# Scatter-adds of routed tiles: each waits for the one of the tile ahead, in place of two in flight

## The diff under test

Ahead of the copy of its indices, each `put` but the first waits for the scatter-add of the tile directly ahead of it, which is on the other buffer and the other semaphore, in place of the one of two tiles ahead. `later(i, b, n)` is true where 2i + b is at least n (n is 1 if left out).

```diff
             def put(i, b):
 
                 j = 2 * i + b
-                if later(i, b, 2):
-                    pool.wait_ge(added[b], 16 * i)
+                if later(i, b):
+                    pool.wait_ge(added[1 - b], 16 * (i + b))
                     pool.sem_inc(passed, 1)
                 pool.tensor_copy(scur[:, b:b + 1], sidx[:, bass.ds(j, 1)]).then_inc(idx2_ok, 1)
                 pool.wait_ge(idx2_ok, j + 1)
```

## What the kernel has to compute

```python
h_expert = _swiglu(flat @ expert_in_w.T)
rows = jnp.arange(S)[:, None]
comb = jnp.zeros((S, E), flat.dtype).at[rows, disp].add(topv)
cnt = jnp.zeros((S, E), flat.dtype).at[rows, disp].add(1.0)
routed = cnt @ expert_out_bias
for e in range(E):
    routed = routed + comb[:, e:e + 1] * (h_expert @ expert_out_weight[e].T)
return (out_shared + routed).reshape(Bx, Tx, Cx)
```

## Where the time went without the edit

| what | before |
|---|---|
| median of 3 runs | 692.76 us (692.2 to 693.35) |
| the profiled execution, its own time | 692.77 us |
| its span in the trace | 691.0 us |
| PE busy | 675.6 us (98%) |
| POOL (GpSimd) busy | 201.0 us (29%) |
| `L479` POOL DMA_INDIRECT `out<-y,scur` | x27, 44.0 us, mean 1630 ns |
| `L465` POOL DMA_INDIRECT `got<-hid,gcur` | x27, 30.4 us, mean 1125 ns |
| chain that ended last, share of PE | 89% |

### One profiled run, no edit

How to read it: one execution, slowest core, us unless ns; L and a number is a source line. 1 busy time by engine, 2 the same in 40 slices (tenths; PEclk the granted TensorE clock), 3 DMA queues, 4 the chain that set the end, 5 groups by cost and what they waited for, 6 DMA issues and landing times.

```text
span 691.0 us, 12281 instructions
## 1 busy us (share of the span) xinstructions
PE 675.6 (98%) x4041; PEld 409.6 (59%) x4042; DVE 313.7 (45%) x709; ACT 296.6 (43%) x432; POOL 201.0 (29%) x218
## 2 busy tenths in 40 slices
PE   9999999999999999999999999999998999999994
PEld 4667676675556666666655555556654555555552
DVE  5898887468365553443306775523225311011110
ACT  5776565503475554545615434422106422222220
POOL 3302001059200111111212443331006754554442
PEclk9999999999999999999999999999999999999998
DMA  9610000005342232001110323135536766666653
GB/s 252 160 63 1 2 1 1 5 12 184 122 154 90 68 114 91 31 30 40 50 59 2 122 69 115 62 121 176 172 105 194 202 137 133 118 128 126 134 105 46
DMA packets 17761, 65.60 MB, mean 95 GB/s; under 512 B 2354, under 2 KB 2694, under 8 KB 13755
## 3 DMA queue, kind: packets, MB, share of 16 engines
q1 hardware_dynamic: 6929, 35.40, 16.0%
q0 software_dynamic: 7776, 21.24, 14.7%
q10 hardware_dynamic: 3018, 8.46, 3.6%
HBM read 49.80 MB, written 15.28 MB: 94 GB/s over the span
## 4 chain that ended last, share of the span: by engine, by line
PE 89%; ACT 3%; DVE 2%; POOL 2%; issue 1%; DMA 1%; POOLq 0%; ACTq 0%; DVEq 0%; SPq 0%
PE ps L1441 71%; PE ps L1617 6%; PE ps L1546 4%; PE ps L1763 3%; PE ps L1600 1%; PE ps L1667 1%; DMA got<-hid,gcur 1%; PE ps L1477 1%; ACT wslots L514 1%; PE ps L1490 1%; DMA x_sb<-x 1%; PE ps L1658 0%; DVE st L869 0%; ACT z L536 0%; ACT ft L686 0%
## 5 line engine op out<-in xcount | busy, mean ns | idle before, releaser
L1441 PE MATMUL ps<-wslots,heT 128*128 x648 | 145.9, 382 | 0.9 <-ACT heT L780 0.6
L1441 PE MATMUL ps<-wslots,fT 128*125 128x512 f16 x480 | 107.1, 380 | 0.3
L1441 PEld LDWEIGHTS ps<-wslots,heT 128*128 128x128 f16 x648 | 63.8, 98 | 72.3 <-issue 3.5
L1441 PE MATMUL ps<-fT,wslots 128*128 128x417 f16 (+1 forms) x576 | 102.4, 340 | 0.0
L1441 PEld LDWEIGHTS ps<-wslots,fT 128*125 128x125 f16 (+1 forms) x480 | 64.4, 136 | 35.6 <-DVE fT L1143 0.5
L1441 PEld LDWEIGHTS ps<-fT,wslots 128*128 128x128 f16 x576 | 55.9, 97 | 45.4
L832 DVE SCALAR_TENSOR_TENSOR wslots<-stage,wslots 128x2048 f16<-128x2048 f32 x30 | 69.9, 2333 | 25.8 <-ACT wslots L514 25.8
L1407 DVE COPY heT<-ps 128x1024 f16<-128x1024 f16 x27 | 18.7, 691 | 117.0 <-PE ps L1763 117.0
L434 POOL TENSOR_TENSOR he<-h,he 125x512 f16<-125x512 f32 x20 | 23.1, 1155 | 157.0 <-ACT he L706 157.0
L514 ACT ACTIVATE wslots<-stage 128x2048 f16<-128x2048 f32 x30 | 57.0, 1904 | 26.0 <-DVE acc L1399 17.7
L479 POOL DMA_INDIRECT out<-y,scur x27 | 44.0, 1630 | 61.0 <-ACT y L802 41.6
(11 more groups left out here) (253 smaller groups left out, 873.8 us busy)
## 6 DMA issues: line engine op xcount, KB each, us to landing
stage<-weights SPq DMA_DIRECT2D x31, 1024.0 KB, 4.9
hid<-he ACTq DMA_DIRECT2D x10, 500.0 KB
out<-acc ACTq DMA_DIRECT2D x10, 250.0 KB
x_sb<-x SPq DMA_DIRECT2D x1, 1120.0 KB
x_sb<-x SPq DMA_DIRECT2D x1, 672.0 KB
out<-pad ACTq DMA_DIRECT2D x2, 256.0 KB, 2.2
x_sb<-x SPq DMA_DIRECT2D x1, 448.0 KB
got<-hid,gcur POOLq DMA_INDIRECT x27, 5.0
```

Of the source, the lines that this page charges most:

```text
L1441: ins = pe.matmul(out_ap, left(lh, k), right(rh, k), start=start and k + lh + rh == 0, stop=stop and k == blocks - 1 and lh == 1)
```

## A guess before measuring

TensorE's products were taken to bound the stage of routed tiles, with the new wait fitting under them. The sum was 692.8 + 0.9 (end) + 0.2 (start, counted as 0 to 0.5) = 693.9 us, range 692.9 to 696.5 us.

## On the chip

New time over old: 1.0084, so slower.

| what | before | after |
|---|---|---|
| median | 692.87 us (692.2 to 693.35, 4 runs) | 698.72 us (697.88 to 699.17, 4 runs) |
| ratio to before | | 1.0084, 95% interval 1.0066 to 1.0101 |
| the profiled execution, its own time | 692.77 us | 699.17 us |
| its span in the trace | 691.0 us | 697.4 us |
| TensorE's wait for `got`, from 520 us on | 2.2 us | 6.7 us |

The kernel became 5.9 us slower. Their busy time is nearly what it was (44.0 us before), but the idle time ahead of them is 25.8 us where it was 61.0 us, since GpSimd now spends that time ahead of the copy of `scur`.

What follows compares the result with a forecast made beforehand.

Steps and rivals of the forecast that it cites:

- within 0.2%: Whole kernel: the time stays within 0.2% of the kernel before; chance 0.52.
- slower: Whole kernel: slower than before by over 0.2%; chance 0.45.
- The price of a link in the steady stage, 6.0 us: Steady stage: scatter-adds start at least 4.8 + 0.2 + 0.2 + 0.8 = 6.0 us apart, fitting with 0.1 us to spare.
- The end, 0.9 us: Last two scatter-adds: 6.0 us apart in place of 5.09, adding 0.9 us, all behind the last product.
- The start of the stage, 0 to 0.5 us: First tiles: second scatter-add about 1.7 us later, mostly hidden as the next index copy waits anyway; 0 to 0.5 us.
- The landing of 7.6 us: Start of the stage: the first scatter-add takes up to 7.6 us to land.
- 0.2 us for the semaphore: Each wait between scatter-adds on GpSimd: estimated semaphore cost of 0.2 us, part of the 6.0 us.
- 2.8 us between a gather's landing and its use: Steady stage: gather lands about 637.4, TensorE transposes its rows at 640.2; some 2.8 us of lag cannot reach TensorE.
- The way that was named for a clearly slower time, 698 us: Some 24 tiles: wait costs 0.3 us more, 6.3 us a tile; lag grows to 4.8 us, eating the gather's slack.

## Afterwards

### Why the prediction was wrong

The forecast was 693.9 us (692.9 to 696.5), with "within 0.2%" a little ahead of "slower". Measured were 698.72 us, 5.9 us or 0.84% slower than before.

**The main cause.** The change makes each scatter-add wait for the landing of the one ahead, and at the start of the stage of routed tiles such a link (from the start of one scatter-add to the start of the next) takes longer than a product: the first two took 9.10 and 9.30 us, where the kernel before has 7.11 and 6.62 us. The first scatter-add took 7.9 us to land, with weight loads under way, and GpSimd's own instructions are stretched beside VectorE's splits of weight units. The scatter-adds of tiles 0 and 5 are 38.65 us apart in place of 33.05: 5.6 us, most of it from these two links. The gathers stand behind the scatter-adds in GpSimd's program, so TensorE gets its rows late. Its waits for gathers grew from 2.2 to 6.7 us, and its transposes are 5.66 us late from tile 6 on.

This lateness stays to the end because TensorE has no idle time left in which to make it up: from 560 to 660 us it is busy for 100.00 of 100 us in both kernels, and its last transposes are 5.73 us late. The runs agree. With the new wait on tile 1 alone no later scatter-add is tied to its neighbour, and still the 4.2 us that TensorE had lost by tile 6 were there at its last transposes; that kernel was 4.1 us slower. With the wait from tile 2 on it was 4.0 us slower, and with it from tile 6 on only 1.0 us. So the wait on tile 1 alone and the waits behind it alone each cost about two thirds of the whole, and the two costs do not add up.

**The price of a link in the steady stage, 6.0 us, and that it fits under the products: right.** From 600 us on the links took 5.96 to 6.25 us and the average pace did not change (122.29 us for the 20 tiles from 5 to 25, in both kernels). With the new wait from tile 6 on, 21 such waits and the end together cost 1.0 us. As a lower bound 6.0 us was a little high: with the wait from tile 2 on, the scatter-adds of tiles 5 and 6 are 5.78 us apart.

**The end, 0.9 us: right.** The last two scatter-adds had been 5.09 us apart, as the last product has no transposes beside it, and are now 5.96 us apart: 0.87 us. In the other runs with the wait at the end it was 0.6 to 1.0 us.

**The start of the stage, 0 to 0.5 us: wrong, and this is the step that failed.** The prediction saw that the first scatter-add lands late and that the second then starts about 1.7 us later; it came 2.2 us later. It then held that the next gather's index copy waits for GpSimd's slow phase beside VectorE anyway, so that the delay would be hidden. Three things were missed.

First, only one link was priced. The landing of 7.6 us that it used was in fact the second scatter-add's in the kernel before. Given to that one too, it makes the third start at 532.1 (the second's start) + 7.6 + 1.2 (semaphore, copy, issue) = 540.9 us in place of 537.00, an estimate from the rows of the kernel before and the prediction's own 0.2 us for the semaphore; it started at 541.87 us.

Second, the slow phase does not stay where it was. VectorE's split began at 531.98 us, and now it caught the DMA instruction of the second scatter-add, 3.19 us in place of 1.61, and the next split caught the index copy of the third, 1.75 us in place of 0.20.

Third, the prediction counted on 2.8 us between a gather's landing and its use, a figure of the steady stage. The gather of tile 5 started 1.84 us late, and with a landing of 4.4 us, as before, its rows would have been there at 541.2 us, just when TensorE was ready for them (541.1); it took 8.6 us to land, and TensorE waited 4.5 us. And nothing was said on how lateness is made good. TensorE has no idle time behind the start, so what it loses there is paid in full. The scatter-adds have a margin of about 0.1 us a tile, and in the run that moved the gather of tile 5 ahead they took 121.25 us from tile 5 to tile 25 in place of 122.29: 1.0 us came back to them in 20 tiles, and none to TensorE.

In the kernel before, an index copy that started at 531.42 us ended at 534.12, with the end of VectorE's split (531.80 to 534.09 us), which reads `stage` and `wslots`. The Trainium skill, "SBUF — State Buffer", section "🔬 SBUF: two separate sides", says that VectorE and GpSimd share a pair of ports: of a VectorE operation with two SBUF inputs and a GpSimd operation that reads SBUF, whichever starts first holds the pair for its whole instruction, and the other is blocked. The trace agrees on the blocking, as the copy ended 0.03 us after the split. It does not agree on the order: by its recorded start the copy came 0.38 us ahead of the split, and it was the one that waited.

**The way that was named for a clearly slower time, 698 us, gave nearly the right time by the wrong mechanism.** It had each of 24 tiles take 6.3 us in place of 6.1. From tile 5 to tile 25 the average is 6.11 us in both kernels. That its sum comes near the measured time is luck.

**What was believed after the result, and fell.** The trace after shows one striking row, TensorE's wait of 4.5 us for the gather of tile 5. With the weight load beside it left out that wait was 1.2 us and the kernel took 698.63 us; with that gather moved ahead there was no wait at tile 5 and the kernel took 697.43 us (median of 697.35, 697.43 and 699.36). So taking the stall away gave back 0.1 and 1.3 us, not 4.5. Either way the scatter-add of tile 5 was still some 5 us late. The stall is where the lateness reaches TensorE first, and when it is taken away most of the lateness arrives a tile or two later: with the gather moved ahead, in waits of 1.18 and 0.88 us and in small gaps, which together make TensorE 3.55 us late by tile 9. With the new wait on tile 1 alone it is different: there the scatter-adds had nearly caught up by tile 3 (545.01 us against 544.11), and the stall at tile 5's gather, with a second product below full clock, is where the 4.1 us were lost.

**What stays open.** With three weight loads left out of both kernels, the change cost 3.8 us (694.2 against 690.38), so some 2 us of the 5.9 belong to the loads. About 1 us is the end. That the remaining 2.8 us or so come from instructions held beside VectorE's splits is read from stretched rows (2.92 and 2.82 us for a DMA instruction of 1.60, 1.67 us for a copy of 0.20). No run leaves the splits out, so this part is not shown. Which of several waits of about the same length is followed by a slow stretch of TensorE's clock stays open too.

### What to carry to other kernels

When two transfers in flight become one, compare the link (landing, semaphore, index copy, issue) with the pace of the work in every stage, not only in the steady one: add the links of the worst few tiles, with their own landings and held instructions. Then ask which engine ends up late: if it is the one that is never idle in the steady stage, its lateness is paid in full at the end. What the chain of transfers itself can win back is its margin times the number of tiles left. A long wait in the trace after a change may be only the place where lateness surfaces, so look for the same lateness with that wait taken away.

### What the runs showed of the hardware

In these traces an indirect DMA instruction on GpSimd is stretched beside a VectorE operation just as a copy is: 3.19 us in place of 1.60, and its transfer lands later by about as much (6.0 us in place of 4.7 with three weight loads left out, with 2.92 us in place of 1.60 for the instruction).

A gather of 128 rows lands in 4.4 to 5.5 us in the steady stage and in 8.6 us beside a weight load of 1 MB. With that load left out it took 6.3 us at the same place, 536.6 us, still more than in the steady stage.

TensorE's clock fell behind some of these waits, and not behind others of the same length. In the kernel before, the product that followed a wait of 2.2 us took 7.04 us and the granted clock of 534 to 541 us was 0.76 of full speed. In the kernel after, the product behind the wait of 2.3 us ran at full clock (5.35 us), and the transposes and the product behind the wait of 4.5 us took 1.86 and 7.11 us in place of 1.06 and 5.35; from 545 to 550 us the granted clock was 0.50, the level of 1.2 GHz. Against the slow product of the kernel before that is 0.9 us more, so the clock explains little of the 5.9 us. With the new wait from tile 2 on, or from tile 6 on, no product was below full clock.
